# The out products take in the old state on TensorE and are copied by ScalarE; one accumulating transfer per quarter feeds the norm; three places for weights

**Profiler page.** How to read it: one execution, slowest core, us unless ns; L and a number is a source line. 1 busy time by engine, 2 the same in 40 slices (tenths; PEclk the granted TensorE clock), 3 DMA queues, 4 the chain that set the end, 5 groups by cost and what they waited for, 6 DMA issues and landing times. The chain is left out here.

```text
span 4634.9 us, 41476 instructions
## 1 busy us (share of the span) xinstructions
PE 3075.0 (66%) x12610; PEld 2216.0 (48%) x12610; DVE 3567.8 (77%) x3372; ACT 1507.0 (33%) x2663; POOL 1742.9 (38%) x1110
## 2 busy tenths in 40 slices
PE   7677773754768758768758759759768227655554
PEld 5555552533546546646536546536546115323232
DVE  6999998268888888888888888887887852656564
ACT  5444452143343343343343443443343310000000
POOL 0000000036565565566566565566565650000000
PEclk9888886876878978879879879879879668555555
DMA  7454543264577567577567568567557526999999
GB/s 292 199 234 183 249 174 138 98 183 104 141 195 191 151 181 208 129 192 217 137 179 218 140 177 224 129 177 205 151 148 206 119 63 241 422 423 423 423 423 399
DMA packets 249936, 982.84 MB, mean 212 GB/s; under 512 B 16320, under 2 KB 85440, under 8 KB 235408
## 3 DMA queue, kind: packets, MB, share of 16 engines
q1 hardware_dynamic: 172960, 654.67, 39.0%
q0 software_dynamic: 42992, 174.98, 18.7%
q10 hardware_dynamic: 33792, 151.00, 7.9%
HBM read 640.54 MB, written 184.32 MB: 178 GB/s over the span
## 5 line engine op out<-in xcount | busy, mean ns | idle before, releaser
L1207 DVE TENSOR_TENSOR_SCAN st<-dA,work_ps 128x1152 f32<-128x1152 f32 x384 | 980.7, 2554 | 224.2 <-DMA xy<-st 73.7
L829 PE MATMUL mm_ps<-us,wring 128*128 128x288 f32 x3072 | 773.7, 414 | 405.4 <-DVE zs L1232 203.7
L998 ACT ACTIVATE dA<-xy,neg_a 128x256 f32<-128x256 f32 x1536 | 651.5, 497 | 934.5 <-DVE st L1207 875.0
L829 PEld LDWEIGHTS mm_ps<-us,wring 128*128 128x128 f32 x3072 | 593.2, 194 | 582.2 <-DVE us L1217 160.2
L771 POOL TENSOR_TENSOR st<-st,bc 128x1152 f32<-128x1152 f32 x288 | 803.6, 2790 | 176.9 <-DVE st L1207 176.1
L829 PE MATMUL mm_ps<-hid,wring 128*128 128x288 f32 x2304 | 622.6, 433 | 131.6 <-DVE zs L1232 79.2
L371 PE MATMUL sums<-xb,st_con 128*128 128x288 f32 x2048 | 534.8, 426 | 204.8 <-DMA xb<-x_dram 204.8
L829 PEld LDWEIGHTS mm_ps<-hid,wring 128*128 128x128 f32 x2304 | 465.5, 204 | 288.3 <-issue 91.6
L371 PEld LDWEIGHTS sums<-xb,st_con 128*128 128x128 f32 x2048 | 409.8, 201 | 329.4 <-issue 211.1
L1402 DVE TENSOR_TENSOR xa<-xa,acc 128x1152 f32<-128x1152 f32 x256 | 336.6, 1351 | 270.3 <-DMA xa<-x_dram 256.5
L1191 DVE TENSOR_TENSOR work_ps<-bc,work_ps 128x1152 f32<-128x1152 f32 x384 | 521.5, 1358 | 8.7 <-DVE work_ps L1186 1.3
(11 more groups left out here) (159 smaller groups left out, 3798.7 us busy)
## 6 DMA issues: line engine op xcount, KB each, us to landing
xb<-x_dram SPq DMA_DIRECT2D x64, 2304.0 KB, 14.0
xa<-x_dram SPq DMA_DIRECT2D x64, 2304.0 KB, 49.1
out_dram<-xa ACTq DMA_DIRECT2D x64, 2304.0 KB, 33.3
wring<-outw_dram SPq DMA_DIRECT2D x128, 768.0 KB, 5.1
xy<-st POOLq DMA_DIRECT2D x144, 576.0 KB, 5.6
wring<-inp_dram SPq DMA_DIRECT2D x96, 768.0 KB, 4.7
odd<-st POOLq DMA_DIRECT2D x120, 576.0 KB, 5.2
wring<-pe_dram SPq DMA_DIRECT2D x48, 1024.0 KB, 5.3
```

The lines of the kernel that those rows point to most:

```text
L829: ins = pe.matmul(mm_ps[:, k, 0:TOK], lhs(n), rhs(n), start=(n == 0), stop=(n == ksteps - 1))
L998: ins = act.activation(v, d, func, bias=bias, scale=neg_a[:, h, a:a + 1])
L1207: dve.tensor_tensor_scan(st[:, n % NST, :], dA[:, n % NDA, :], drive_ps, 0.0, ALU.mult, ALU.add).then_inc(scanned, 1)
```

**Starting point.**

| what | value |
|---|---|
| median of three runs | 4634.86 us (4611.57 to 4642.03) |
| the profiled execution | 4636.56 us, span 4634.9 us |
| VectorE / TensorE / GpSimd / ScalarE busy, whole span | 3567.8 / 3075.0 / 1742.9 / 1507.0 us |
| one middle slot, 2000 to 2360 us: VectorE / TensorE / GpSimd / ScalarE busy | 307.8 / 267.3 / 220.9 / 144.1 us of 360 |
| one matmul of an out product (128x288, 3072 of them) | 414 ns |
| one scan (128x1152, 384 of them) | 2554 ns |
| one of GpSimd's accumulating transfers (576 KB), issue to landing | 5.2 to 5.6 us |

**Reference program.**

```python
def layer(x, ...):
    v = group_norm(x, 32 groups)
    tok = mean over 8x4 patches of v          # 3x3 = 9 tokens per image, 2048 channels
    tok = layer_norm(tok @ pe_w + pe_b)       # 768
    xs, z = split(tok @ in_w)                 # 1536 each
    xc = silu(depthwise conv, width 3, over the 9 tokens of xs)
    d_r, Bp, Cp = split(xc @ xproj_w)         # 48, 16, 16
    delta = softplus(d_r @ dtproj_w + dtproj_b)
    for t in 9 tokens:                        # the recurrence, 16 states
        s = exp(delta*A)*s + delta*Bp*xc
        y[t] = sum over states of s*Cp
    out = ((y + xc*D) * silu(z)) @ out_w      # 2048 channels
    return bilinear resize of the 3x3 to 24x12
x = x + layer(x)                              # four times
```

**Change tried.** TensorE adds a 13th matmul to each out product, the identity times the old state, so the product's bank holds the new state. ScalarE copies the bank over the old state two steps later, which frees the bank. For the next norm, GpSimd issues per quarter one accumulating transfer that adds the new state to P and to R at once; P is loaded straight into its place in `xy` (now part of `xr`). VectorE's additions for these go, and so does its scaling of the modes by `en`: `statistics` and the constants carry that factor now, and the group norm's start multiplies by it once. The ring for weights has three places of 12x128 columns instead of two of 16x128; the pe weights are cut into eight parts and the xp weights into three. The step constants move.

```diff
-BACK_STEP = [2, 3, 4, 6, 7, 8, 9, 10, 12, 13, 14, 15, 16, 17, 18, 19]
-CHUNK_STEP = [BACK_STEP[c * JC + JC - 1] + 1 for c in range(CHUNKS)]
+BACK_STEP = [4, 5, 6, 7, 7, 8, 9, 10, 12, 13, 13, 14, 14, 15, 16, 17]
+COPY_LAG = 2
+
+STATE_STEP = [BACK_STEP[c * JC + JC - 1] + COPY_LAG for c in range(CHUNKS)]
+CHUNK_STEP = [n + 2 for n in STATE_STEP]
...
-DT_STEP = [[XP_STEP + 1, 5, 20][m // MT] for m in range(KI)]
-Z_STEP = [n for n in (0, 1, 11, GN_STEP - 1, LN_STEP, LN_STEP + 2) for _ in range(2)]
+DT_STEP = [[XP_STEP + 1, 8, 21][m // MT] for m in range(KI)]
+SIZES_LAG = 2
+Z_STEP = [n for n in (0, 5, 13, GN_STEP + 1, LN_STEP, IN_STEP[-1] + 1) for _ in range(2)]
...
-    wring = sb("wring", [P, 2, CJ * P], F32)
+    wring = sb("wring", [P, WR, WT * P], F32)
...
-    xy = sb("xy", [P, 2, CHUNKS * CHUNK], F32)
-    ld = sb("ld", [P, 4 * CHUNK], F32)
+    xr = sb("xr", [P, HALVES * CHUNKS + 2, CHUNK], F32)
+    tok = sb("tok", [P, KH * TOK], F32)
...
+    def p_and_r(h, c):
+
+        return xr[:, h * CHUNKS + c:RING + c % 2 + 1:RING + c % 2 - h * CHUNKS - c, :]
...
+            def add_state(t, h, c):
+
+                for j in range(c * JC, (c + 1) * JC):
+                    k, n = t.bank("out", j)
+                    pool.wait_ge(mm_free[k], FREE + n + 1)
+                pool.wait_ge(pr_full[c % 2], ((t.s + 1) * (CHUNKS // 2) + c // 2 + 1) * 32)
+                pool.sem_inc(pool_steps, 1)
+                pool.dma_start(p_and_r(h, c), twice(lds[:, c % 2, :]), accum_op=ALU.add).then_inc(pr_added[c % 2], 16)
...
+                    if t.back is not None and t.front is not None:
+                        for c in on(n, STATE_STEP):
+                            add_state(t, 1 - t.h, c)
...
-                    ins = pe.matmul(mm_ps[:, k, 0:TOK], lhs(n), rhs(n), start=(n == 0), stop=(n == ksteps - 1))
+                    ins = pe.matmul(mm_ps[:, k, 0:TOK], lhs(n), rhs(n), start=(n == 0), stop=(not plus and n == ksteps - 1))
+                if plus:
+                    ins = pe.matmul(mm_ps[:, k, 0:TOK], ident, plus(), start=False, stop=True)
                 ins.then_inc(mm_done, 1)
...
+            def copy_out(t, n):
+
+                for j in on(n - COPY_LAG, BACK_STEP):
+                    c, k = j // JC, t.bank("out", j)[0]
+                    act.wait_ge(mm_done, t.made("out", j))
+                    act.activation(chunk4(lds[:, c % 2, :])[:, :, j % JC, :],
+                                   mm_ps[:, k, 0:TOK].rearrange("p (g n) -> p g n", g=HG), ACT.Copy).then_inc(mm_free[k], 1)
...
-                for j in on(n - 1, BACK_STEP):
-                    c, k = j // JC, t.bank("out", j)[0]
-                    if j % JC == 0:
-                        dve.wait_ge(s_full[c % 2], ((s + 2) * (CHUNKS // 2) + c // 2 + 1) * 16)
-                    dve.wait_ge(mm_done, t.made("out", j))
-                    v = chunk4(lds[:, c % 2, :])[:, :, j % JC, :]
-                    dve.tensor_tensor(v, v, mm_ps[:, k, 0:TOK].rearrange("p (g n) -> p g n", g=HG), ALU.add
-                                      ).then_inc(mm_free[k], 1)
...
-                    dve.tensor_tensor(xy[:, h, c * CHUNK:(c + 1) * CHUNK], ldp[k], lds[:, k, :], ALU.add).then_inc(p_sum, 1)
-                    dve.tensor_tensor(ldr[k], ldr[k], lds[:, k, :], ALU.add).then_inc(r_sum, 1)
...
-                if g == GROUPS - 1:
-                    dve.tensor_tensor(images(uv), images(uv), en, ALU.mult).then_inc(yhat_ready, 1)
-                else:
-                    o.done(dve.tensor_tensor(images(uv), images(uv), en, ALU.mult))
+                to_modes(dve, o, along_y(tmp, MT * HB), along_y(uv, MT * HB), yhat_ready if g == GROUPS - 1 else None)
```

More of the change, by code:

```diff
@@ L41 @@
 MB = 4
+WR = 3
+WT = 12
+XW = KI // 3
+PEW = KH * CJ // WT
 NZ = 4
@@ L73, in interpolation, with energy_scales @@
     return r
+def energy_scales():
+    con, _ = constants()
+    return [float(np.sqrt(con[0, C_EN + k])) for k in range(T)]
 def constants():
@@ L94, in constants @@
     con[:, C_ONE:C_ONE + P] = 1.0 / HID
[L95 to L99, removed]
+    en = 0.5 * e / n
+    con[:, C_RS:C_RS + T] = 1 / (e * en)
+    con[:, C_PS:C_PS + T] = e / (lam * n * (PIX // T)) / en
+    con[:, C_LE:C_LE + T] = lam / e * en
+    con[:, C_EN:C_EN + T] = en ** 2
+    con[:, C_IE:C_IE + T] = en / e
     rmat = np.kron(ry, rx).T
@@ L157, in __init__ @@
                 todo += [("in", i) for i in on(n, IN_STEP)]
-                todo += [("xp", i) for i in range(2) if n == XP_STEP]
+                todo += [("xp", i) for i in range(KI // XW) if n == XP_STEP]
                 todo += [("dt", m) for m in on(n, DT_STEP) if m < MT]
@@ L162, in __init__ @@
         self.product = {e: i for i, e in enumerate(e for e in every if e[0] != "xp")}
[L163 to L167, removed]
+        self.chunks, self.at = [], []
+        for n, todo in enumerate(self.steps):
+            for kind, i in todo:
+                if kind == "pe":
+                    begun = [w for w in range(PEW) if w * WT // CJ == i]
+                    self.chunks += [("pe", w, ("pe", (w * WT + WT - 1) // CJ)) for w in begun]
+                    self.at += [n] * len(begun)
+                elif kind in ("out", "xp"):
+                    self.chunks.append((kind, i, (kind, i)))
+                    self.at.append(n)
+                elif kind in ("in", "z") and i % 2 == 0:
+                    self.chunks.append((kind, i, (kind, i + 1)))
+                    self.at.append(n)
+        assert not front or [e[0] for e in self.chunks[-WR:]] == ["xp"] * WR
+        self.chunk = {(kind, i): n for n, (kind, i, _) in enumerate(self.chunks)}
 FIRST, SLOT_0, MIDDLE, SLOT_LAST, ENDING = (Plan(*which) for which in (
@@ L173 @@
 ROUND = 2 * len(MIDDLE.product), 2 * len(MIDDLE.chunks)
-assert ROUND[0] % MB == 0
+assert ROUND[0] % MB == 0 and ROUND[1] % WR == 0
 class Order:
@@ L269, in to_modes @@
     o.link(dve.scalar_tensor_tensor(dst(2), src(1), -2.0, dst(0), ALU.mult, ALU.add))
-    o.link(dve.tensor_tensor(dst(0), dst(0), src(1), ALU.add))
+    last = dve.tensor_tensor(dst(0), dst(0), src(1), ALU.add)
+    if ready:
+        last.then_inc(ready, 1)
+    else:
+        o.link(last)
 def along_x(buf, n):
@@ L517, in layers @@
     rexp = sb("rexp", [P, TOK], F32)
[L518 to L521, removed]
+    RING = HALVES * CHUNKS
+    xy = xr[:, 0:RING, :].rearrange("p (h c) n -> p h (c n)", h=HALVES)
+    ldr = [xr[:, RING + k, :] for k in range(2)]
+    tok2 = xr[:, RING:RING + 2, :].rearrange("p k n -> p (k n)")[:, 0:KH * TOK]
     mm_ps = ps("mm_ps", [P, MB, 512], F32)
@@ L533, in layers @@
     vec_full = sem("vec_full")
-    w_full = [sem(f"w_full{i}") for i in range(2)]
+    w_full = [sem(f"w_full{i}") for i in range(WR)]
     pr_full = [sem(f"pr_full{i}") for i in range(2)]
@@ L537, in layers @@
     s_stored = [sem(f"s_stored{i}") for i in range(2)]
+    pr_added = [sem(f"pr_added{i}") for i in range(2)]
     bc_stored = sem("bc_stored")
@@ L573, in totals, with twice @@
         return odd[:] if m % 2 else xy[:, h, KI * TOK:KI * TOK + NS * TOK]
+    def p_and_r(h, c):
+        return xr[:, h * CHUNKS + c:RING + c % 2 + 1:RING + c % 2 - h * CHUNKS - c, :]
+    def twice(v):
+        return v.unsqueeze(1).broadcast_to([P, 2, CHUNK])
     def adds(s, n):
@@ L582, in layers, with __init__ @@
     class Slot:
-        def __init__(self, plan, s, l, h, before, rounds, back, here, front):
+        def __init__(self, plan, s, l, h, before, rounds, back, here, front, ago=None):
             self.plan, self.s, self.l, self.h = plan, s, l, h
-            self.products, self.chunks = before[0], before[1] // 2 + rounds * ROUND[1] // 2
+            self.products, self.chunks, self.turns = before[0], before[1], rounds * (ROUND[1] // WR)
             self.rounds, self.uses = rounds * ROUND[0], rounds * (ROUND[0] // MB)
-            self.back, self.here, self.front = back, here, front
+            self.back, self.here, self.front, self.ago = back, here, front, ago
         def made(self, *e):
@@ L621, in each_slot @@
             run(Slot(MIDDLE, l * 2 + 2, l + 1, 0, after(*start, MIDDLE), l, l, l + 1, l + 1))
-        run(Slot(SLOT_LAST, LAST, LAYERS - 1, 1, after(*start), LAYERS - 1, LAYERS - 1, LAYERS - 1, None))
-        run(Slot(ENDING, LAST + 1, None, 0, after(*start, SLOT_LAST), LAYERS - 1, LAYERS - 1, None, None))
+        last = Slot(SLOT_LAST, LAST, LAYERS - 1, 1, after(*start), LAYERS - 1, LAYERS - 1, LAYERS - 1, None)
+        run(last)
+        run(Slot(ENDING, LAST + 1, None, 0, after(*start, SLOT_LAST), LAYERS - 1, LAYERS - 1, None, None, last))
     def row(w, l, chunk):
@@ L640, in finished, with store_s, load_pr @@
             def finished(t, e):
[L642 to L645, removed]
+                if e[0] == "xp":
+                    return xp_done, KI // XW * (t.s + 1) + e[1] + 1
+                return mm_done, t.made(*e)
             def load_s(h, c):
                 sp.dma_start(lds[:, c % 2, :], s_d[h, c]).then_inc(s_full[c % 2], 16)
```

(89 more changed lines are left out.)

74 lines of the change are left out of this document (42 added, 32 removed).

**Outcome.** The kernel needs nearly the same time, 0.38% more.

The changed kernel takes 4646.35 us (median of 12 runs, 4635.9 to 4667.1) against 4631.21 us before (12 runs): a ratio of 1.0038, interval [1.0022, 1.0054]. It is 0.4% slower, where 4510 us was forecast.

What follows compares the result with a forecast made beforehand. VectorE was taken to bound a middle slot, with TensorE pacing the stretch after the change. Seven slots gaining 112 us, slot 0 about 15 us more and the ending losing 7 us gave about 120 us: 4510 us, range 4390 to 4620.

Steps and rivals of the forecast that it cites:

- at the end about 15 us for the copy, the accumulating transfer of twice 576 KB and the square: End of the way from first out product to norm: about 15 us, within the 119 to 132 us counted after the change.
- A middle slot, forecast to gain 16 us (9 to 23 us): Each of seven slots gains about 16 us, 112 us together, in place of the 40 us VectorE alone would allow.
- TensorE needs 119 to 132 us from the first out product to the norm: First out product to group norm's start: fifteen products, four z products, sums, dt and an end, against 133.4 us before.
- The upper price of a product, 6.3 us: Out products on TensorE: the thirteenth matmul moves them from 5.82 us apart to about 6.3 us.
- The lower one, 5.5 us: Out products on TensorE: 5.5 us apart if the third weight place removes the small gaps between matmuls.
- Through a middle slot VectorE is the limiter: Middle slot before the change: VectorE busy 300 to 308 of 360 us; afterwards TensorE paces this stretch.
- The rival: GpSimd's queue: 28 transfers each holding the scan 9 us, 250 us, giving about 4770 us; slower by over 1%: 0.07.
- The smaller terms: Slot 0 gains about 15 us more; the ending, with nothing to overlap, loses 7 us.

**Why the prediction was wrong.**

**The outcome's main cause.** The work that the accumulating transfers took over was free where it stood, and the transfers were not. With the transfers alone taken out, and so without any addition to P and R, the changed kernel took 4541.1 us instead of 4646.4 us: they cost 105 us. With VectorE's two sums per quarter put back in their place it took 4531.1 us: that work, 127 us more of VectorE's busy time than without it (3481.8 against 3354.9 us), costs nothing there. The transfers therefore bought nothing, and ate the 100 us that the rest of the change gains.

**The step that failed: "at the end about 15 us for the copy, the accumulating transfer of twice 576 KB and the square".** The prediction priced one transfer per slot, the last of four, in this term; the other three have no term in its sum. Each of the four costs: 24 of them cost 105 us, 4.4 us each. A middle slot, forecast to gain 16 us (9 to 23 us), lost 5 us (363.9 us instead of 358.9 us); without the transfers it gains 10.8 us and with the sums on VectorE 12.2 us, both inside that range. Most of the cost lies where the prediction had none: from the end of the first out product to that of the last one it is 127.5 us with the transfers and 115.0 us with the sums on VectorE (means of the six middle slots, from TensorE's rows). From there to the norm it is 26.1 against 21.9 us; so the 15 us were too few even without a transfer.

**TensorE needs 119 to 132 us from the first out product to the norm.** This count was too short as well, but it did not decide the outcome. The means are 153.6 us for the changed kernel, 137.9 us without the transfers and 136.9 us with the sums on VectorE. The upper price of a product, 6.3 us, was right, as TensorE's rows of the changed kernel show:

```profile
2414.74 5.98 PE L889 MATMUL mm_ps<-us,wring 128*128 128x288 f32 x24
2420.56 0.65 PE L891 MATMUL mm_ps<-lds,con 128*128 128x288 f32 x2
2421.05 5.98 PE L889 MATMUL mm_ps<-us,wring 128*128 128x288 f32 x24
```

The lower one, 5.5 us, came from a misread row: a product of twelve matmuls has 24 records in the trace, not twelve. Here and in the kernel before they start 0.2425 us apart, 5.82 us for the product, with no idle time between them that a third place for weights could remove. The step constants also changed which products stand in the stretch: 545 records against 496, of which the additions of the old state are 32. That the slot's gain without transfers falls into the forecast range is therefore in part luck: it did not come from a shorter way from first product to norm, which was 133.4 us before the change in the slot that the prediction read.

**"Through a middle slot VectorE is the limiter", and TensorE after the change.** The second half agrees with the runs: without the transfers, adding VectorE's sums again costs nothing, and TensorE is busy for 94 to 95% of the stretch in the slots looked at. That TensorE paces it then is read from this; no run made TensorE's work shorter there. The first half was read from the mean of a slot, 300 to 308 of 360 us. In the stretch that was changed, from the last modes to the norm's start, TensorE was already busy for 125.8 of 144.5 us and VectorE for 120.2 us; which of them set the pace before the change was not tested.

**The rival, that transfers share GpSimd's program and hold up the recurrence's additions, which the scan needs (9 us for each of 28, 250 us).** It was right that the transfers outweigh the gain, at half its price (there are 24, since the last slot needs none). Its path is not borne out. The scan's waits for GpSimd's additions went from 117 us before to 326 us in the changed kernel, but they are 369 us without the transfers, 105 us faster, and 429 us with the transfers on ScalarE's queue, 75 us faster. Such a sum of waits does not measure loss.

**Where those 105 us arise** is argued, not shown. GpSimd comes to a transfer late (in the slot looked at 18 us after the quarter's last copy) and the transfer takes 10.6 us (median) to land. Three engines stand in program order for the landing: ScalarE for its squares (227 us in all), TensorE for the norm's sums (120 us), and SyncE before it reloads the old state's buffer (176 us), with the next weights behind it. When ScalarE issues the same bytes as a plain copy right after the quarter's last copy, these waits fall to 39, 52 and 22 us, and the kernel takes 4571.8 us: 75 us back. When ScalarE and TensorE get their signal at issue, and only SyncE still waits for the landing (216 us), TensorE waits for weights instead, 57 us in place of 19 us, and the kernel takes 4614.8 us: 32 us back. TensorE's waits for the transfers' landing or signal, for out weights and for the old state follow the times: 138 us in the changed kernel, 86 us with early signals, 52 us with ScalarE issuing, 38 us without transfers. This speaks for the landing, which comes late, as the cost. It is not separated from the 1.2 us that each issue takes GpSimd, from the extra reading of an accumulating transfer, or from the lower clock granted to TensorE in that stretch (0.88 against 0.95 in the slots looked at).

The thirteenth matmul is not the limit while the transfers are there: leaving it out gave 12 us, and TensorE then waited 150 us instead of 120 us for the transfers. Without the transfers it was not tried.

**The smaller terms.** Slot 0 with the first one gained 20 us (the second norm starts at 1103.5 us instead of 1123.5 us) where 15 us was forecast. The last slot, which has no transfers, gained 17 us from the last norm to the last modes (500.9 us instead of 518.2 us), of which one step of the recurrence only moved ahead of the norm. From the last modes to the end it is 846.3 us instead of 839.7 us, a loss of 7 us as forecast; with the thirteenth matmul left out it is 840.4 us. The six middle slots lost 30 us, where 96 us of gain was forecast. In the two profiled executions these terms cancel; the medians of all runs are 15 us apart. The rest of a middle slot fell from 213.1 to about 201 us in every variant, of which one step of the recurrence only moved over the border. What else shortened it, and what makes up the 100 us that the rest of the change gains (the copies on ScalarE, the energy scaling, the third weight place, the moved products), was not tried one by one.

**What to carry to other kernels.**

Read the limiter from the stretch where the work stands, with a window cut at the two events that bound it, and not from the mean of a whole loop body; and test it by putting the work back. With its sums put back VectorE was busy for 122 of 145.5 us in this stretch, and still they cost nothing. Before work is given to a transfer, ask when the engine that issues it comes to it, and which engines then stand in program order for its landing, the one that issues the loads among them. Here each accumulating transfer of 1152 KB cost the kernel 4.4 us, and two additions of 128x1152 elements on an engine with slack cost nothing. When one part of a bundle eats the gain of the others, a run that undoes that part alone shows it at once: it left a kernel 2.2% faster than the one before (interval 1.8 to 2.6%).

**What the runs showed of the hardware.**

An accumulating transfer of 1152 KB took GpSimd 1.2 us to issue and landed 10.6 us (median) after its start; the same bytes as a plain copy issued by ScalarE took 0.6 us and 11.2 us.

Additions of 576 KB that GpSimd issued within 9 us of such a transfer landed late: after 9.7 us (median of 18, against 5.8 us for the others) behind one on GpSimd's queue, and after 9.3 us (22, against 5.7 us) behind one on ScalarE's. Not all of this is the transfer's doing. The same 18 additions, by their number in the program, landed after 8.6 us in the kernel without transfers, and the same 22 after 6.7 us. So a transfer goes with 1 to 3 us more, on either queue; what else makes the additions slow at these places was not looked into. I had expected the other queue to spare them. The Trainium skill says in its page "DMA: Bandwidth & Descriptors", section "Issuing engines are not separate DMA queues", that transfers of all issuing engines end up on the same 16 DMA engines and interleave there. That the additions came no sooner with the transfers on the other queue fits it, but no run here shows it by itself.
